# Symmetric score blocks shared out over the four row tiles, with six blocks taken by transposition

### Which function is being tuned?

```python
u = jnp.einsum('bid,bjd->bij', h, h) / temper        # h: (16, 512, 384), u: 512 x 512, symmetric
a = jax.nn.softmax(u, axis=-1)
delta = a * adjacency_matrix
attn = delta / (jnp.sum(delta, axis=-1, keepdims=True) + 1e-10)
hl = h @ wl.T + b_l
hs = h @ ws.T + b_s
hr = h @ wr.T + b_r
ctx = attn*upper @ hl + diag(attn)*hs + attn*lower @ hr
h = relu(layernorm(ctx) * g + beta)
```

### What was edited?

Which score blocks are computed and which are mirrored.

Before, rows 0 to 3 compute blocks (0,1,2,3), (1,2,3), (2,3) and (2,3). Now they compute (0,1,2), (1,2,3), (2,3) and (0,3), each block of the upper triangle (or its mirror image) once, and six blocks are mirrored. The moving operand and the output of row 3 are two blocks of 128 columns that do not lie side by side. ScalarE now copies from all four rows, and TensorE's transpositions wait for the last of these copies; they go into all four rows. No row is complete before the transpositions, so the exponential of row 0 (and its row maximum in layer 1, which moves from section E to section F) comes after them too.

```diff
--- before.py
+++ after.py
@@ -175,7 +175,11 @@
         return {j: (k[0], 1 - k[1]) for j, k in before.items() if k}
 
 
-    ROW_KEYS = [(b, l, t) for s, b, l in LOOP if l in SOFT and s in "EF" for t in ([0] if s == "E" else range(1, NT))]
+    ROW_KEYS = keys("F", SOFT, NT)
+
+
+    OWN = [(0, 1, 2), (1, 2, 3), (2, 3), (0, 3)]
+    MIRRORED = [(0, 1), (0, 2), (1, 2), (1, 3), (2, 3), (3, 0)]
     MAX_KEYS = [(b, l, t) for b, l, t in ROW_KEYS if l in MAXED]
     V_KEYS = [(b, l, i) for k, b, l, i in jobs if k == "V"]
 
@@ -250,9 +254,9 @@
         stored = [signal(f"stored{b}", ["o"], 32) for b in range(2)]
 
         full = {k: signal("full_" + k, ROW_KEYS if k == "U" else [(b, l, i) for kk, b, l, i in jobs if kk == k], 1,
-                          {"T": NC, "U": 1}.get(k, 0))
+                          {"T": NC}.get(k, 0))
                 for k in ("T", "U", "M", "V", "HS", "D", "C", "UA", "UB")}
-        row1_done = signal("row1_done", keys("E", SOFT, 1), 1, 1)
+        own_done = signal("own_done", keys("E", SOFT, NT), 1, NT)
 
         masks_done = ctx.enter_context(nc.semaphore("masks_done"))
         mask_step = ctx.enter_context(nc.semaphore("mask_step"))
@@ -262,7 +266,7 @@
         htlo_done = signal("hTlo_done", keys("T", BOTH, NC), 1, NC)
         max_done = signal("max_done", MAX_KEYS)
         nmax_done = signal("nmax_done", MAX_KEYS)
-        above_done = signal("above_done", keys("E", SOFT, 2), 1, 2)
+        above_done = signal("above_done", keys("E", SOFT, NT), 1, NT)
         exp_done = signal("exp_done", keys("F", BOTH, NT))
         masked_done = signal("masked_done", keys("F", SOFT, NT))
         diag_done = signal("diag_done", keys("F", SOFT, NT))
@@ -539,12 +543,12 @@
             def complete_scores(b, l, it):
 
 
-                pe.wait_ge(above_done.sem, above_done.at(e_turn(it, b, l), (b, l, 1)))
-                for t in range(1, NT):
+                pe.wait_ge(above_done.sem, above_done.at(e_turn(it, b, l), (b, l, NT - 1)))
+                for t in range(NT):
                     dst = bank[bank_of[("U", b, l, t)]]
-
-                    for j in range(min(t, NT - 2)):
-                        ins = pe.transpose(dst[:, j * P:(j + 1) * P], (upper, lower)[j][:, t - 1 - j, :], ident[:, :])
+                    for k, (i, j) in enumerate(MIRRORED):
+                        if j == t:
+                            ins = pe.transpose(dst[:, i * P:(i + 1) * P], (upper, lower)[k // NT][:, k % NT, :], ident[:, :])
                     ins.then_inc(full["U"].sem, 1)
 
             def run(s, b, l, it, last):
@@ -565,14 +569,14 @@
                         if i == 0:
                             wait_h(b, l, it)
                         cols = slice(i * P, (i + 1) * P)
-                        to = slice(min(i * P, S - MIN_COLS), S)
+                        step = OWN[i][1] - OWN[i][0]
+
+                        def own(a):
+                            return a.rearrange("p (t q) -> p t q", q=P)[:, OWN[i][0]:OWN[i][-1] + 1:step, :]
+
                         dst = open_bank(job, it, last)
-                        ins = split_product(dst[:, to], [(hthi[b][:, c, cols], htlo[b][:, c, cols], hthi[b][:, c, to], htlo[b][:, c, to])
-                                                         for c in range(NC)])
-                        if i == 0:
-                            ins.then_inc(full["U"].sem, 1)
-                        if i == 1:
-                            ins.then_inc(row1_done.sem, 1)
+                        split_product(own(dst[:, :]), [(hthi[b][:, c, cols], htlo[b][:, c, cols], own(hthi[b][:, c, :]), own(htlo[b][:, c, :]))
+                                                       for c in range(NC)]).then_inc(own_done.sem, 1)
                     if kind == "M":
                         side, oc = divmod(i, NC)
                         if i == 0:
@@ -653,7 +657,7 @@
 
             pe.wait_ge(masks_done, 3)
             pe.wait_ge(const_done, 3)
-            turns(pe, run, [*full.values(), row1_done])
+            turns(pe, run, [*full.values(), own_done])
 
         def source_of(kind, b, l, i):
             return bank[bank_of[(kind, b, l, i)]]
@@ -691,12 +695,12 @@
                                    scale=vecs["rs"][:, b, l, t:t + 1]).then_inc(norm_done.sem, 1)
 
             def softmax_exp(b, l, t, it):
-                act.wait_ge(nmax_done.sem, nmax_done.at(e_turn(it, b, l) if t == 0 else it, (b, l, t)))
+                act.wait_ge(nmax_done.sem, nmax_done.at(it, (b, l, t)))
                 act.activation(e[:, t, :], source_of("U", b, l, t)[:, :], ACT.Exp, bias=vecs["nmax"][:, b, l, t:t + 1],
                                scale=SCALE, accum_out=vecs["esum"][:, b, l, t:t + 1]).then_inc(exp_done.sem, 1)
 
             def plain_exp(b, l, t, it):
-                act.wait_ge(full["U"].sem, full["U"].at(e_turn(it, b, l) if t == 0 else it, (b, l, t)))
+                act.wait_ge(full["U"].sem, full["U"].at(it, (b, l, t)))
                 act.activation(e[:, t, :], source_of("U", b, l, t)[:, :], ACT.Exp, scale=SCALE,
                                accum_out=vecs["esum"][:, b, l, t:t + 1]).then_inc(exp_done.sem, 1)
 
@@ -742,12 +746,13 @@
 
                     act.wait_ge(alo_done.sem, alo_done.at(it if (b, l) == (0, 0) else ago(it, 1), (1, 3, NT - 1)))
 
-                    act.wait_ge(full["U"].sem, full["U"].at(it, (b, l, 0)))
-                    act.activation(upper[:, 0:NT - 1, :], source_of("U", b, l, 0)[:, P:S].rearrange("p (j q) -> p j q", q=P),
-                                   ACT.Copy).then_inc(above_done.sem, 1)
-                    act.wait_ge(row1_done.sem, row1_done.at(it, (b, l, 0)))
-                    act.activation(lower[:, 0:NT - 2, :], source_of("U", b, l, 1)[:, 2 * P:S].rearrange("p (j q) -> p j q", q=P),
-                                   ACT.Copy).then_inc(above_done.sem, 1)
+                    for t in range(NT):
+                        held = [k for k, (i, j) in enumerate(MIRRORED) if i == t]
+                        first = MIRRORED[held[0]][1]
+                        place = (upper, lower)[held[0] // NT][:, held[0] % NT:held[-1] % NT + 1, :]
+                        act.wait_ge(own_done.sem, own_done.at(it, (b, l, t)))
+                        act.activation(place, source_of("U", b, l, t)[:, first * P:(first + len(held)) * P].rearrange("p (j q) -> p j q", q=P),
+                                       ACT.Copy).then_inc(above_done.sem, 1)
                 if s == "F" and soft:
 
                     act.wait_ge(diag_done.sem, diag_done.at(it, (b, l, 0), 1))
@@ -872,10 +877,6 @@
                     for t in range(NT):
                         stats_x(b, 0, t, it)
                     aggregate_x(b, 0, it)
-                if s == "E" and l in MAXED:
-
-                    dve.wait_ge(above_done.sem, above_done.at(it, (b, l, 0)))
-                    row_max(b, l, 0, it)
                 if s == "E" and not soft:
                     for i in range(2 * NC):
                         dve.wait_ge(mhi_done.sem, mhi_done.at(it, (b, l, i)))
@@ -897,7 +898,7 @@
                             gain(guest[0], guest[1], t, guest[2])
                     if (b, l) == (0, 0) and not in_first(it):
                         offset_x(1, 0, x_turn(it, 1, 0))
-                    for t in range(1, NT if l in MAXED else 1):
+                    for t in range(NT if l in MAXED else 0):
                         row_max(b, l, t, it)
                     for i in range(2 * NT):
                         value_lo(b, l, i, it)
```

### Where does the old version spend its time?

The page is one execution under the profiler, slowest core; times in us unless marked ns, Lnnn a source line. Parts: engine busy times, 40 slices in busy tenths (PEclk is TensorE's granted clock), DMA queues, the critical chain, the costliest instruction groups (busy, mean ns, idle before and its releaser), DMA issues.

```text
span 2548.5 us, 39534 instructions
## 1 busy us (share of the span) xinstructions
PE 2498.9 (98%) x14496; PEld 2381.1 (93%) x14496; DVE 1754.0 (69%) x4620; ACT 1096.0 (43%) x2093; POOL 1048.3 (41%) x1174
## 2 busy tenths in 40 slices
PE   7999999999999999999999999999999999999997
PEld 6998999999999999999999999999999999999897
DVE  4786577865768567785577856778567785677756
ACT  4443444444444434434443344434444443444443
POOL 3245541354314543245431555225452253523444
PEclk9999999999999999999999999999999999999999
DMA  6202141111311212121221212212123021331110
GB/s 218 94 13 106 71 151 66 72 57 51 134 66 72 75 65 101 66 90 60 83 89 57 91 60 102 90 37 90 60 102 107 20 91 59 111 108 37 39 59 26
DMA packets 80912, 200.48 MB, mean 79 GB/s; under 512 B 6480, under 2 KB 39760, under 8 KB 80720
## 3 DMA queue, kind: packets, MB, share of 16 engines
q1 hardware_dynamic: 80720, 197.95, 22.6%
HBM read 171.19 MB, written 26.74 MB: 78 GB/s over the span
## 4 chain that ended last, share of the span: by engine, by line
PE 74%; DVE 15%; ACT 4%; POOL 4%; issue 2%; DVEq 0%; ACTq 0%; POOLq 0%
PE bank L518 70%; PE bank L562 3%; DVE n L1017 2%; DVE n L1014 2%; DVE stats L1028 2%; DVE n L1010 1%; ACT n L684 1%; DVE xstats L812 1%; DVE e L913 1%; ACT n L690 1%; DVE x L863 1%; DVE vlo L798 1%; ACT e L695 1%; POOL hs L1102 1%; PE bank L619 1%
## 5 line engine op out<-in xcount | busy, mean ns | idle before, releaser
L518 PE MATMUL bank<-whi,hThi 128*128 128x384 f32 x1536 | 520.9, 339 | 5.1 <-ACT e L695 2.9
L518 PE MATMUL bank<-wlo,hThi 128*128 128x384 f32 x1536 | 517.6, 337 | 0.0
L518 PE MATMUL bank<-whi,hTlo 128*128 128x384 f32 x1536 | 517.5, 337 | 0.0
L1119 POOL TENSOR_TENSOR hTlo<-hTf,hThi 128x512 fp32r<-128x512 f32 x192 | 249.5, 1307 | 318.4 <-ACT hTf L733 311.7
L518 PEld LDWEIGHTS bank<-whi,hThi 128*128 128x128 f32 x1536 | 289.7, 189 | 7.4 <-issue 3.6
L518 PEld LDWEIGHTS bank<-wlo,hThi 128*128 128x128 f32 x1536 | 289.9, 189 | 1.4
L518 PEld LDWEIGHTS bank<-whi,hTlo 128*128 128x128 f32 x1536 | 289.6, 189 | 0.0
L737 ACT ACTIVATE vhi<-bank 128x512 fp32r<-128x512 f32 x192 | 113.1, 595 | 385.6 <-PE bank L518 385.6
L518 PE MATMUL bank<-vhi,hThi 128*128 128x256 f32 (+1 forms) x768 | 240.3, 313 | 5.5 <-issue 5.5
L518 PE MATMUL bank<-vhi,hTlo 128*128 128x256 f32 (+1 forms) x768 | 237.2, 309 | 0.0
L518 PE MATMUL bank<-vlo,hThi 128*128 128x256 f32 (+1 forms) x768 | 237.0, 309 | 0.0
(11 more groups left out here) (133 smaller groups left out, 6081.0 us busy)
## 6 DMA issues: line engine op xcount, KB each, us to landing
whi<-w_kept SPq DMA_DIRECT2D x84, 576.0 KB, 3.9
wlo<-w_kept SPq DMA_DIRECT2D x84, 576.0 KB, 4.9
adjT<-in_adj_t_dram SPq DMA_DIRECT2D x16, 1024.0 KB, 7.4
adj<-in_adj_dram SPq DMA_DIRECT2D x16, 1024.0 KB, 9.5
xin<-in_x_dram SPq DMA_DIRECT2D x32, 384.0 KB, 3.2
out_dram<-x SPq DMA_DIRECT2D x32, 384.0 KB, 2.9
w_kept<-whi SPq DMA_DIRECT2D x12, 576.0 KB, 5.6
w_kept<-wlo SPq DMA_DIRECT2D x12, 576.0 KB, 6.3
```

Of the source, the lines that this page charges most:

```text
L518: ins = pe.matmul(dst, a, c, start=(k == 0), stop=(k == total - 1))
L1119: pool.tensor_tensor(htlo[b][:, c, :], htf[:, relu_done.index[(b, l, c)] % HRING, :], hthi[b][:, c, :].bitcast(F32), ALU.subtract).then_in ...
```

### How fast was the old version?

| | before |
|---|---|
| time, median of 3 | 2550.09 us (2550.07 to 2550.48) |
| profiled execution: its time / its span | 2550.22 / 2548.5 us |
| TensorE (PE) busy | 2498.9 us, 98% of the span, 14,496 matmuls |
| VectorE (DVE) / ScalarE (ACT) / GpSimd (POOL) busy | 69% / 43% / 41% |
| mean granted TensorE clock | 0.995 |
| idle time of PE with a releaser, largest sum | 13.8 us in 8 waits, of which one is 11.9 us |
| ACT copy of three blocks / two blocks of scores to SBUF | 0.49 / 0.39 us |
| ACT idle before the first of these copies in the stage shown below | 8.89 us, until PE's row product |

### What was predicted before the run?

TensorE, busy 98% of the span, was taken to bound the kernel; 0.48 us less 0.11 us a stage, net 0.37 us times 32 stages, gives 11.8 us: forecast 2538.3 us, range 2535 to 2545 us.

### What happened to the run time?

Change in run time: -0.18%.

| | before | after |
|---|---|---|
| time, median of 17 runs each | 2549.76 us | 2544.74 us (2544.22 to 2545.73) |
| ratio, 95% interval | | 0.9982 (0.9975 to 0.9988) |
| span of the profiled execution | 2548.5 us | 2542.9 us |
| TensorE busy / not busy | 2498.9 / 49.6 us | 2487.2 / 55.7 us |

What follows compares the result with a forecast made beforehand.

Steps and rivals of the forecast that it cites:

- What a stage saves: TensorE's score stage: 0.48 us removed by the first row, 0.11 us added by a transposition, net 0.37 us a stage.
- the shorter row 0: Score stage on TensorE: the 512-column row becomes a 384-column one, 2.06 - 1.58 = 0.48 us less a stage.
- the sixth transposition: Transpositions of the score stage on TensorE: one more is needed, costing 0.11 us a stage.
- row 3's two separate blocks: Row 3's score product: such a form takes 1.08 us in the second block, half of two contiguous rows' 2.15; nothing charged.
- times 32 stages: Whole kernel: the net 0.37 us of TensorE work saved counts in each of 32 score stages, 11.8 us.
- The new wait on row 3's copy: Transpositions wait for ScalarE's copy of row 3: 0.39 us copy, some 1.58 us available, about 1 us of slack left.
- the way to the other side: ScalarE or VectorE free score banks late; TensorE waits over 0.6 us a stage, giving back 19 us: about 2557 us; slower 0.05.

### Why was the prediction right in direction and wrong in size?

The main cause: three of the four score stages of a pair pay and the fourth does not, because the stretch around it is held by a chain of other engines and took 38.7 us before and after the change; and the first pair loses 2 us at the start of the program. TensorE was relieved of 11.7 us of work (2498.9 to 2487.2 us busy), but its idle time grew by 6.1 us, so the span fell by 5.6 us and the median time by 5.0 (2549.76 to 2544.74). The time lies just inside the stated 2535 to 2545 us, but the gain is less than half of the 11.8 us forecast.

- *What a stage saves.* The forecast took 0.48 us for the shorter row 0, less 0.11 us for the sixth transposition, and nothing for row 3's two separate blocks. This held: the stage went from 5.79 to 5.30 us, row 3 took 1.08 us, and the 11.7 us of busy time are about 32 times 0.37.
- *The step that failed: "times 32 stages".* The forecast read from a TensorE that is busy for 98% of the span, with a list of waits that "holds only a few single ones", that each microsecond of its work counts. But that list had a wait in every pair, 4.7 us in 8 times, for VectorE's additions to hs ahead of the last diagonal blocks in layer 1 of the second graph. A small wait that recurs can mean that another engine ends last there, and here it did: the stretch up to this wait took 38.7 us before and after the change, and the wait grew from 4.7 to 8.3 us. This takes 8 x 0.37 = 3.0 us from the sum.
- *How far this is shown.* Giving the row its 512 columns back in the first graph's layer 1 cost 3.1 us (4.1 by spans), about the 3.4 expected: that stage is TensorE's. With 1.4 us a pair taken from VectorE's chain (statistics over 32 of 384 columns) the wait vanished, the stretch fell to TensorE's own 37.55 us, and the kernel gained 12.1 us by medians, 10.2 us by spans, on top of the change. With the 512 columns given back in the second graph's layer 1 as well, the stretch took 38.05 us, 0.50 us more: once the chain is short, TensorE's work shows there. So the chain of the other engines held this stretch.
- *What is open.* With VectorE's chain as it is, the 512 columns in the second graph's layer 1 cost 2.0 us, not nothing, probably since the row maxima behind them are pushed back as well. And 0.88 us a pair added to VectorE just there made the wait longer by 5.9 us and the kernel slower by only 0.25 us (0.9 by spans). So what is lost at this wait can come back behind it: there a later wait, for ScalarE's normalised rows, went from 0.3 us a pair to nothing. Taking work off the chain paid in full and adding work to it cost almost nothing; most of that difference is not explained.
- *A term the forecast did not have: the order on ScalarE at the start.* The first weights are rounded behind ScalarE's copies of the scores. Copying from all four rows put this 2.2 us later, and the first value product waited 4.1 us in place of 2.1. With the rounding back behind row 1's copy the wait was 2.1 us again and the kernel 3.0 us (span) to 3.8 us (median) faster. The first pair was 2.0 us late at the end of layer 1, where 1.1 us of gain from three stages were due, so it lost 3.1 us. Of these, 2.0 are this wait and 0.4 a wait for an exponential (2.9 to 3.3 us); the rest is not ascribed.
- *The sum.* 11.8 forecast, less 3.0 for the fourth stage, less 3.1 in the first pair: 5.7 us, against 5.6 us in the span. The 3.1 is read from the same two profiles, so this shows where the gain was lost, not why.
- *The new wait on row 3's copy, and the way to the other side* (score banks freed too late, 0.6 us in each stage). Neither appeared: no wait of TensorE for ScalarE's copies is in the list, and the one for an exponential is a single one, in the first pair.

### What carries over to other kernels?

A busy share of 98% doesn't mean that every stage of a loop is that engine's: look in the list of waits for the ones whose count is the number of turns, however short, and measure the stretch from the point where that chain starts to the wait. Where the stretch keeps its length, as here, work removed inside it only lengthens the wait. The length of a wait alone does not tell the time, though: the one that grew by 5.9 us cost under 1 us. (The Trainium skill, Perfetto Trace Analysis, "Optimization Strategy", says to look for the gaps of the engine within a regime and follow their semaphores; here gaps of 0.5 us told more than the 98%.) And where a change makes an engine wait for something later, read what stands behind it in that engine's program, the one-off work of the start too.

### What did the runs show of the hardware?

A VectorE operation with two inputs of 128x384 took 1.53 us in place of 0.62 us when a GpSimd operation was under way as it began: it began at 1430.65 us, GpSimd's ran from 1430.21 to 1431.77, and VectorE's ended at 1432.18, 0.41 us later. This is no single case. In the profiles of before and after, the two lines that add the bias to n (L1014 and L1017, then L1015 and L1018) ran 512 such operations: 440 took 0.62 us, and all 72 that began during a GpSimd operation ended 0.41 to 0.42 us after it, whatever was left of it. The Trainium skill, SBUF — State Buffer, "SBUF: two separate sides", says that such operations and GpSimd's share a pair of ports that one holds for a whole instruction while the other is blocked; the trace agrees with it here. With half a microsecond's shift another operation met GpSimd's and took 1.16 us. This may be a reason why such chains don't answer in proportion to added work, but no run here isolates it.

At the start of the program the matmuls are slower: 384 columns start 0.32 us apart in place of 0.175 until about 24.1 us in the profile of the changed kernel, 22.8 us in that of before, and 21.2 us in that with the rounding moved. TensorE had been idle for 3.55 us ahead of these products. The record of the granted clock shows 1.00 there (18.2 to 24.1 us of the changed kernel), while the same distance of 0.32 us came with a granted clock of 0.50 at 31.4 to 33.3 us, soon after TensorE had been idle for 4.1 us. So the matmuls of the start ran as at the lower of the two levels, 1.2 GHz, and the record does not show it. I can't say what sets the moment at which they speed up; single profiles differ by over a microsecond for it.
